# Preparation in four groups of loads, rows of ones by DMA, B and C products in two column groups, values projected last

## What was changed

The loads come in four groups, each with a semaphore of its own (`route_in`, `table_in`, `conv_in_sem`, `rest_in`), and the routing goes first. The ranks within the sorted order come from two products in bf16 and running sums on VectorE, in place of 88 small f32 products. The gathered weights go to other buffers, among them `xT`, so ScalarE waits for their save before the loop. The rows of ones come by DMA instead of GpSimd memsets. B and C of the two halves of the sequence go to partitions 0 to 31 and 32 to 63 of one PSUM bank, in alternating order, and VectorE splits them as 64 rows of 512. The values are projected after all of q and k, and VectorE keeps them after nine of the raw units.

```diff
# loads (sync engine)
-            for dst, src in loads:
-                sp.dma_start(...).then_inc(weights_in.sem, 16)
-            sp.wait_ge(prep_mm.sem, PREP_MM)
-            sp.wait_ge(prep_dve.sem, PREP_DVE)
...
-            sp.dma_start(trig, a["c_trig"]).then_inc(trig_in.sem, 16)
+            load(route_loads, route_in)       # 7 small ones
+            load(table_loads, table_in)       # tok_w (2 MB), emb_T, emb_rows, tok_b
+            load(conv_loads, conv_in_sem)     # conv_in_w, in_w, conv_b, in_b
             sp.wait_ge(ids_clear.sem, 1)
             load_ids(0)
+            load(rest_loads, rest_in)         # the other 21
+            sp.wait_ge(prep_mm.sem, TABLE_MM)
+            sp.dma_start(trig, a["c_trig"]).then_inc(trig_in.sem, 16)
             sp.wait_ge(w_gathered.sem, 16 * SORTED)
-            sp.dma_start(w_sorted[:, 0:EARLY_W * DC * D], w_stream[:, :]).then_inc(w_saved.sem, 16)
-            sp.dma_start(w_sorted[:, EARLY_W * DC * D:], late_w_first).then_inc(w_saved.sem, 16)
-            sp.wait_ge(w_saved.sem, 32)
+            for first, part in ((0, w_stream[:, :]), (EARLY_W, mid_w_first), (EARLY_W + 4, end_w_first[0]),
+                                (EARLY_W + 6, end_w_first[1])):
+                cols = part.shape[-1]
+                sp.dma_start(w_sorted[:, first * DC * D:first * DC * D + cols], part).then_inc(w_saved.sem, 16)
+            sp.wait_ge(w_saved.sem, 16 * 4)
+            sp.wait_ge(prep_mm.sem, PREP_MM)
+            sp.wait_ge(prep_dve.sem, PREP_DVE)
# TensorE's order in the preparation: score, table, rank, convolution
+            pe.wait_ge(prep_act.sem, 1)
+            ... score products ...
+            pe.wait_ge(table_in.sem, 16 * len(table_loads))
+            ... table products ...
+            pe.wait_ge(prep_dve.sem, PREP_ROUTE)
+            mm(ps[:, 7, NT * TILES:2 * NT * TILES], earlier, route_bf, start=True, stop=True)
+            mm(ps[:, 7, 2 * NT * TILES:3 * NT * TILES], all_ones, route_bf, start=True, stop=True)\
+                .then_inc(prep_mm.sem, 1)
+            pe.wait_ge(conv_in_sem.sem, 16 * len(conv_loads))
# ScalarE ahead of the loop
             act.wait_ge(prep_dve.sem, PREP_DVE)
+            act.wait_ge(w_saved.sem, 16 * 4)
# VectorE: order routing, sort, pick_tile, table, bias, skip_diag, neg_a, u_bias; the waits
+            dve.wait_ge(route_in.sem, 16 * len(route_loads))
...
+            dve.wait_ge(rest_in.sem, 16 * len(rest_loads))
# B and C products
-                for half in range(NH):
-                    pe.wait_ge(u_ready.sem, u_ready.at(b, EC * NH - 1 + half))
-                    for e in range(EC):
-                        last = mm(ps[0:2 * NS, 4 + half, :], bc_w[:, e, :],
+                pe.wait_ge(u_ready.sem, u_ready.at(b, EC * NH))
+                alone(pe)
+                for e in range(EC):
+                    for half in range(NH):
+                        last = mm(ps[2 * NS * half:2 * NS * (half + 1), 4, :], bc_w[:, e, :],
                                   u[:, e, half * HALF:(half + 1) * HALF], start=(e == 0), stop=(e == EC - 1))
# the rows of ones
-                for r in range(2):
-                    pool.memset(stack[r][1][STACK:STACK + SHIFT, :, :], 1.0).then_inc(att_set.sem, 1)
...
-                pool.memset(stack[2][1][STACK:STACK + SHIFT, :, :], 1.0).then_inc(att_set.sem, 1)
+                for r in range(2):
+                    sp.dma_start(stack[r][1][STACK:STACK + SHIFT, :, :], a["c_ones"].bitcast(BF16))\
+                      .then_inc(att_in.sem, 16)
...
+                sp.dma_start(stack[2][1][STACK:STACK + SHIFT, :, :], a["c_ones"].bitcast(BF16)).then_inc(ones_in.sem, 16)
# q, k and the values
                 project(0, 0, 0)
                 project(1, 4, 0)
-                pe.wait_ge(qk_turned.sem, qk_turned.at(b, 2))
+                project(2, 0, 2)
+                project(3, 4, 4)
+                pe.wait_ge(qk_turned.sem, qk_turned.at(b, 6))
                 for i in range(NT):
                     for c in range(DC):
                         last = mm(tile_bank(i), xT[:, c, span(i)], w_v[:, c, :], start=(c == 0),
                                   stop=(c == DC - 1))
                 last.then_inc(v_mm.sem, 1)
-                project(2, 4, 4)
-                pe.wait_ge(v_ready.sem, v_ready.at(b, 1))
-                project(3, 0, 6)
                 pe.wait_ge(qk_turned.sem, qk_turned.at(b, 8))
# VectorE among the raw units (VALUES = 8)
-                for unit in FIRST:
+                for k, unit in enumerate(FIRST):
                     side_unit(*unit)
+                    if k == VALUES:
+                        keep_values()
```

More of the change, by code:

```diff
@@ L160, in turn_plan @@
     return plan
+VALUES = 8
 FIRST = [("raw", 0, k) for k in range(RAW)] + [("rows", 0, 0)] + [("raw", 1, k) for k in range(EARLY)]
@@ L203, in build @@
         bc_w = sb("bc_w", [P, EC, 2 * NS])
-        bc_b = sb("bc_b", [2 * NS, 1])
+        bc_b = sb("bc_b", [NH * 2 * NS, 1])
         neg_a = sb("neg_a", [P, NS, EC])
@@ L272, in build @@
         pe_T = buf_u[0:PDIM, 3328:3328 + 512].bitcast(F32)
[L273 to L279, removed]
+        token_rows = xn[:, :, :].rearrange("p i n -> p (i n)")
+        table_f = token_rows[:, 0:1024]
+        table_r = token_rows[:, 1024:2048]
+        sigs_T = buf_y[0:PDIM, 3200:3200 + TILES]
+        sign_T = buf_y[0:PDIM, 3216:3216 + TILES]
+        a_log = buf_y[:, 3232:3232 + NS * EC].rearrange("p (n c) -> p n c", c=EC)
+        route_bf = buf_y[:, 3296:3296 + NT * TILES // 2].bitcast(BF16)
+        so_far = buf_y[:, 3328:3328 + NT * TILES].rearrange("p (i t) -> p i t", t=TILES)
+        earlier = buf_y[:, 2176:2176 + P // 2].bitcast(BF16)
+        all_ones = buf_y[:, 2304:2304 + P // 2].bitcast(BF16)
         place = buf_y[:, 2432:2432 + NT * TILES].rearrange("p (i t) -> p i t", t=TILES)
@@ L314, in build @@
         b_rows = w_stream[:, 0:2 * S].rearrange("p (c s) -> p c s", c=2)
-        bc_full = buf_decay[0:2 * NS, 0:S]
-        bc_rest = buf_decay[0:2 * NS, S:2 * S]
-        bc_part = buf_decay[0:2 * NS, 2 * S:3 * S].bitcast(BF16)
+        bc_full = buf_decay[0:NH * 2 * NS, 0:HALF]
+        bc_rest = buf_decay[0:NH * 2 * NS, S:S + HALF]
+        bc_part = buf_decay[0:NH * 2 * NS, 2 * S:2 * S + HALF].bitcast(BF16).rearrange("p (t s) -> p t s", t=2)
         bc_parts = w_v[0:3 * 2 * NS, :, :].rearrange("p c n -> p (c n)")[:, 0:S // 2].bitcast(BF16)
@@ L343, in build @@
         late_w = buf_delta[:, 0:(SORTED - EARLY_W) * DC * D]
-        late_w_first = buf_decay[:, 0:(SORTED - EARLY_W) * DC * D]
+        mid_w_first = buf_scan[:, 2 * S:4 * S]
+        end_w_first = [xT[:, 0, 1:S + 1], xT[:, 1, 1:DC * D + 1]]
         final_h = w_stream[:, 2 * S:4 * S].rearrange("p (i n) -> p i n", i=NT)
@@ L378, in span @@
             return slice(1 + i * P, 1 + (i + 1) * P)
-        weights_in = signal("weights_in")
+        route_in = signal("route_in")
+        table_in = signal("table_in")
+        conv_in_sem = signal("conv_in_sem")
+        rest_in = signal("rest_in")
         preset = signal("preset")
@@ L465, in build @@
         out_added = signal("out_added", STEPS)
-        att_in = signal("att_in", 16 * 3)
-        att_set = signal("att_set", 4)
+        att_in = signal("att_in", 16 * 5)
+        ones_in = signal("ones_in", 16)
+        att_set = signal("att_set", 1)
         qk_mm = signal("qk_mm", 4)
@@ L493, in build @@
         stored = signal("stored", 16)
[L495 to L506, removed]
-        ]
@@ L508, in build @@
-        ALL_IN = 16 * len(loads)
+        route_loads = [
+            (mask_rows, a["c_mask_rows"].bitcast(BF16)), (pe_full, a["c_pe_T"]), (sigs_T, a["sigs_T"]),
+            (part_index, a["c_part"]), (bias_tile, a["c_bias_tile"]), (b_tiles, a["route_b"]), (vocab_col, a["c_vocab"]),
+        ]
+        table_loads = [
+            (tok_w, a["tok_conv_w"]), (emb_T, a["emb_T"]), (emb_rows[VOCAB:P, :], a["emb_rows"]),
+            (tok_b[VOCAB:P, :], a["tok_conv_b"].partition_broadcast(VOCAB)),
+        ]
@@ new lines, in build @@
+        conv_loads = [(conv_in_w, a["mix_conv_w"]), (in_w, a["in_w"]), (conv_b, a["mix_conv_b"]), (in_b, a["in_b"])]
+        rest_loads = [
+            (bias_f, a["bias"].partition_broadcast(BIAS_ROWS)), (ident, a["c_ident"]), (d_skip, a["d_skip"]),
+            (a_log, a["a_log"]), (norm_w[:, :], a["tok_norm_w"].partition_broadcast(P)),
+            (dt_w, a["dt_w"]), (dt_b, a["dt_b"]), (bc_w, a["bc_w"]), (bc_b, a["bc_b"]),
+            (pick_state, a["c_pick_state"].bitcast(BF16)), (out_w, a["out_w"]), (out_w_turned, a["out_w_turned"]),
+            (gate_w, a["gate_w"]), (gate_b, a["gate_b"]), (g1, a["g1"]), (be1, a["be1"]),
+            (g2, a["g2"].partition_broadcast(P)), (be2, a["be2"]), (w_o, a["w_o"]),
+            (ident_bf, a["c_ident_bf"].bitcast(BF16)), (mask_cols, a["c_mask_cols"].bitcast(BF16)),
+        ]
@@ L527, in _, with load @@
         def _(sp):
-            for dst, src in loads:
```

(142 more changed lines are left out.)

16 lines of the change are left out of this document (5 added, 11 removed).

## The program it belongs to

```python
h = tok(x)                      # embedding, 4-tap convolution, rotation, RMS norm
h = h + attn0(layernorm(h))     # state-space scan:
#   u = silu(conv(x) @ in_w + in_b); delta = softplus(u @ dt_w + dt_b)
#   Bt = u @ Bp_w + Bp_b;  Ct = u @ Cp_w + Cp_b         (16 states each)
#   h_t = exp(delta A) h_{t-1} + (delta u) Bt;  y = h_t . Ct + u Dskip;  out = y @ out_w + out_b
h = h + ffn0(layernorm(h))      # top 2 of 4 experts, each two products with a layer norm
h = h + attn1(layernorm(h))     # causal attention: 16 heads of 16, q and k rotated, W_o
h = h + ffn1(layernorm(h))      # each position is routed to 1 of 8 matrices:
#   scores = pe @ sign(tile_sigs).T; idx = argmax(scores); out = x @ W[idx].T + b[idx]
```

## Where the time went without the edit

| what | value |
|---|---|
| time, median of 3 | 5641.01 us (5640.51 to 5645.55) |
| the profiled execution's own time | 5635.32 us |
| its span | 5633.6 us |
| PE busy | 4594.5 us (82%) |
| DVE busy | 3869.5 us (69%) |
| POOL busy | 2362.7 us (42%) |
| ACT busy | 2136.8 us (38%) |
| DMA, mean over the span | 94 GB/s |
| chain that ended last | PE 41%, issue 17%, POOL 17%, DVE 15% |

### One profiled run, no edit

The page is one execution under the profiler, slowest core; times in us unless marked ns, Lnnn a source line. Parts: engine busy times, 40 slices in busy tenths (PEclk is TensorE's granted clock), DMA queues, the critical chain, the costliest instruction groups (busy, mean ns, idle before and its releaser), DMA issues.

```text
span 5633.6 us, 70424 instructions
## 1 busy us (share of the span) xinstructions
PE 4594.5 (82%) x21145; PEld 2069.0 (37%) x21145; DVE 3869.5 (69%) x6490; ACT 2136.8 (38%) x2850; POOL 2362.7 (42%) x1541
## 2 busy tenths in 40 slices
PE   3878888788887888878887888878888787887886
PEld 2315333163332634226341353415433163331633
DVE  2597655976569774786739875497755976559763
ACT  0253253523444234442435325253253522435233
POOL 2195213941158311773118631195212942149311
PEclk7878899788987889878897789978798788987888
DMA  4242322513134041441224332242322414235042
GB/s 142 105 169 77 72 70 80 174 53 78 61 118 164 32 69 68 140 151 43 41 80 158 122 64 43 80 165 91 72 55 86 172 59 80 62 108 176 32 68 87
DMA packets 187460, 530.56 MB, mean 94 GB/s; under 512 B 22566, under 2 KB 66954, under 8 KB 179658
## 3 DMA queue, kind: packets, MB, share of 16 engines
q1 hardware_dynamic: 178650, 501.57, 29.3%
q0 software_dynamic: 8368, 23.73, 1.3%
HBM read 457.32 MB, written 67.11 MB: 93 GB/s over the span
## 4 chain that ended last, share of the span: by engine, by line
PE 41%; issue 17%; POOL 17%; DVE 15%; DVEq 4%; ACT 3%; DMA 2%; SPq 1%; POOLq 0%; ACTq 0%
POOL buf_scan L725 11%; PE ps L1135 6%; DVE part_max L1810 5%; PE ps L1328 5%; PE ps L1414 4%; PE ps L1361 3%; PE ps L1396 2%; POOL xT L706 2%; PE ps L1089 2%; PE ps L1264 2%; PE ps L1286 2%; DVE buf_du L1699 2%; PE ps L1203 2%; DVE exp_bn L1690 2%; DVEq L1692 1%
## 5 line engine op out<-in xcount | busy, mean ns | idle before, releaser
L725 POOL TENSOR_TENSOR buf_scan<-buf_scan,buf_decay 128x1024 f32<-128x1024 f32 x512 | 1196.1, 2360 | 220.2 <-DVE buf_scan L1675 220.2
L1810 DVE TENSOR_REDUCE part_max<-ps 128x1 f32<-128x512 f32 (+3 forms) x1216 | 729.3, 654 | 194.0 <-PE ps L1364 121.2
L913 ACT ACTIVATE ps<-buf_delta,neg_a 128x1024 f32<-128x1024 f32 x512 | 572.5, 1118 | 680.6 <-DVE buf_scan L1675 676.5
L997 ACT ACTIVATE buf_decay<-ps 128x1024 f32<-128x1024 f32 (+2 forms) x640 | 590.3, 939 | 565.2 <-PE ps L1396 562.6
L1178 PE MATMUL ps<-buf_scan,ident 64*64 64x512 f32 x4096 | 749.0, 814 | 37.1 <-POOL buf_scan L725 36.1
L1168 PE MATMUL ps<-w_v,pick_state 96*128 96x512 bf16 x1024 | 416.0, 498 | 332.9 <-DVE xT L1656 175.1
L782 POOL TENSOR_SCALAR_AFFINE_SELECT buf_decay<-buf_decay 128x256 f32<-128x256 f32 (+1 forms) x384 | 183.7, 483 | 1003.2 <-ACT buf_decay L997 1001.9
L1675 DVE TENSOR_TENSOR_SCAN buf_scan<-ps,xT 128x1024 f32<-128x1024 f32 x256 | 580.2, 2276 | 24.6 <-ACT ps L913 23.1
L1675 DVE TENSOR_TENSOR_SCAN buf_scan<-ps,xn 128x1024 f32<-128x1024 f32 x256 | 580.5, 2275 | 19.1 <-ACT ps L913 15.0
L1168 PEld LDWEIGHTS ps<-w_v,pick_state 96*128 96x128 bf16 x1024 | 68.8, 105 | 923.7 <-DVE xn L1656 372.0
L693 POOL DMA_INDIRECT w_stream<-sorted_out_dram,slot x72 | 68.6, 953 | 739.2 <-DMA sorted_out_dram<-buf_scan 718.1
(11 more groups left out here) (237 smaller groups left out, 7604.1 us busy)
## 6 DMA issues: line engine op xcount, KB each, us to landing
buf_decay<-c_rows_dram SPq DMA_DIRECT2D x512, 512.0 KB, 4.1
qk_parts<-buf_delta SPq DMA_DIRECT2D x32, 768.0 KB, 3.5
buf_u<-qk_parts SPq DMA_DIRECT2D x192, 128.0 KB, 5.6
buf_delta<-in_c_trig SPq DMA_DIRECT2D x9, 2048.0 KB, 9.0
buf_decay<-sorted_h_dram SPq DMA_DIRECT2D x9, 1920.0 KB, 8.0
sorted_out_dram<-buf_scan SPq DMA_DIRECT2D x27, 640.0 KB, 3.3
w_stream<-in_w_moe SPq DMA_DIRECT2D x8, 2048.0 KB, 9.9
w_stream<-w_sorted SPq DMA_DIRECT2D x8, 2048.0 KB, 7.7
```

What stands on the lines that cost most here:

```text
L725: nc.gpsimd.tensor_tensor(scan[:, k % RING, :], scan[:, k % RING, :], c_rows[:, k % RING, :], ALU.mult).then_inc(read_out.sem, 1)
L913: nc.scalar.activation(decay[decay_slot(k)], delta[:, c, :], ACT.Exp, scale=neg_a[:, n, c:c + 1]).then_inc(decay_ready.sem, 1)
L997: nc.scalar.activation(probs_view(n % PROBS, cols, heads), heads_view(2 + 2 * (n % SLOTS), cols, heads), ACT.Exp, scale=float(DH) ** -0.5) ...
L1810: nc.vector.tensor_reduce(part_max[:, i, s0 // HALF, heads[0]:heads[-1] + 1], raw_view(bank, cols, heads), AX_X, ALU.max)\
```

## On the chip

Run time went down by 2.5%.

The changed kernel takes 5498.5 us (median of 4, 5492.3 to 5504.6) against 5642.2 (5640.5 to 5645.6): ratio 0.9745, 95% interval 0.9728 to 0.9761, so 144 us less. The profiled execution took 5492.3 us, the fastest of the four.

The account below looks back on a forecast made before the run. The prediction put the changes on the path in the preparation, once, and in two stretches of each of eight batches: 66 (preparation) + 16 (B and C) + 32 (values) = 114 us less, so 5,527 us, range 5,490 to 5,570.

Parts of the forecast that it names:

- the preparation: Before the loop, once: routing needs only seven small loads, scaled tile near 84 us; gain 72 us, 66 in the sum.
- transfers in each other's way: In the preparation: contention of gathers with the remaining loads may take 5 to 15 us of the 72 us gain.
- ScalarE's new wait for the save of the gathered weights: End of preparation: gathers end near 62 us, the 3.9 MB save takes 13, ScalarE's first squares start near 78.
- the rows of ones were off the path: nothing: GpSimd's memsets of ones in each batch: off the path, so replacing them by DMA gains nothing.
- the values, forecast at 32 us: Each batch, values behind q and k: about 6 us earlier, less a 2.3 us copy; net 4 a batch, 32 in all.
- the strongest way for it to be wrong: Placing transfers hold the first maximum, copy adds 2.3 us a batch, save wait eats preparation's gain: about 5,660; slower: chance 0.03.
- The B and C products, forecast at 16 us: Each batch: sixteen records from 6.98 to 3.5–4.8 us, about 0.7 lost waiting for last u; about 2 a batch.

## Afterwards

### Why the time fell, and where the prediction held and missed

The time forecast was 5,527 us with a range of 5,490 to 5,570, and 5498.5 was measured. The total held, 8.5 us inside the lower end of the range. That is in part luck: the gain was 144 us and not 114, a term that was put at nothing is worth 43, and two of the others came about in another way than argued.

**The main cause is the preparation, and its size was forecast well.** It was forecast to bring the first scaled row tile from 156.2 us to about 84, and the trace has 84.74. The first token product starts at 71.4 us instead of 142.5: 71 of the 144 us. With the new preparation alone the kernel took 5559.9 us, by the ratio 83 us (73 to 93) less than the kernel before, and 70 of these are there at its first token product. The routing no longer waits for all loads and for TensorE's weight products, its ranks come from two products instead of a series that took 19 us on the chain before, and the gathers run beside the other loads; no run takes these apart. The rows of the gathers from the changed kernel (duration min, median, max in ns, then first and last start in us):

```profile
L714 POOL DMA_INDIRECT w_stream<-in_w_route,weight_row x8: 946/1050/1723, 30.9 to 42.2; - x8
...
L714 POOL DMA_INDIRECT xT<-in_w_route,weight_row x3: 946/946/946, 48.4 to 50.9; - x3
```

They start at 30.9 us instead of 102.0, and are all issued in 21 us instead of 27. The forecast took 72 us and deducted 6 for transfers in each other's way. Such delay is there, and on the way that sets the start: the last load landed at 55.8 us, where the kernel before had it at 40.3, as by then the queues had also carried most of the gathers (322 GB/s over the first 55.8 us, against 305 over the first 40 before). The start still gained 71 us, about the 72 without the deduction.

**Missed: what ends the preparation.** The prediction let ScalarE's new wait for the save of the gathered weights (their copy to DRAM) end it. The last parts of that save are issued from 61.5 to 63.6 us and transfers of that tensor land at most 9.7 us after issue, so by 73.3:

```profile
L581 SPq DMA_DIRECT2D w_sorted<-xT x2: 1257/1696/2135, 61.5 to 63.6; - x2
...
DMA to landing us min/median/max: 6.7/8.8/9.7
```

ScalarE's first square starts at 75.37 us, behind the sum that VectorE makes of the first token product:

```profile
75.37 0.42 ACT L865 ACTIVATE buf_du<-xn 128x256 f32<-128x256 f32 x1 [8.93 <-DVE xn L1633]
```

What the start does wait for is the last of the 21 remaining loads, on the chain until 55.8 us, and then 14 us of VectorE's work: what needs these loads (the bias in three bf16 parts, the skip diagonal) and its matching of the words. In the kernel with the new preparation alone the chain leads from the same load over ScalarE's copies to the rest of TensorE's weight products, 56.1 to 70.2 us, so two ways of almost the same length begin at that load. The save was some 2 us from holding the start. That the tile came at the time forecast, by a way that was not the one argued, is luck.

**Missed: "the rows of ones were off the path: nothing."** This step failed: the rows of ones are the second largest part. With the memsets put back on GpSimd the kernel took 5548.5 us, 43 us (27 to 59) more than the changed one. The memsets began right behind the last mixing product, beside VectorE's layer norm: two f32 writes from SBUF to SBUF, 0.73 us together without them, then took 6.40 and ended only with the second memset. The same memsets moved behind the layer norm cost nothing (5496.0 us), and without them in the layer norm the stretch from the last mixing product to the first expert product takes 9.6 us instead of 14.9 in every batch. That nothing waits for a memset doesn't say what it runs beside; the slow writes stood in the trace of the kernel before. By the Trainium skill, "SBUF — State Buffer", section "SBUF: two separate sides", VectorE in a two-port mode and GpSimd share a port pair as "an exclusive lock, not a bandwidth split", and whoever comes second waits for the whole instruction. The trace agrees in the waiting: the first write, begun 0.9 us into a memset of 3.51, ended with it, 0.15 us behind. The second write starts about 0.1 us ahead of its memset by the profile and is held all the same, so starts this close don't tell who came first. That these writes ran in that mode is argued from the Trainium skill; no row shows it.

**Missed in its mechanism: the values, forecast at 32 us.** The argument was that the values, moved behind the q and k products, fill the time of VectorE's last rotation and split, 6 us, and that VectorE's copy of them costs 2.3. With the values back between the second and third product the kernel took 5523.7 us, 28 us (12 to 43) more, so the size lies near the forecast, but neither figure shows. The first maximum moved by 1.1 us between the traces of this kernel and the changed one, and by about 2 over the traces of all the kernels timed; the copy has no visible cost. The reason is the transfers that place the q and k parts. In the kernel before they ended almost as late as VectorE: in the second batch the twelfth was issued at 1311.0 us and landed at most 9.4 later, at 1320.4, and the first raw score, behind VectorE's rotation, starts at 1320.75:

```profile
1320.75 0.61 PE L1361 MATMUL ps<-buf_u 96*128 96x128 bf16 x4 [2.58 <-DVE buf_decay L1788]
```

That is 46.1 us behind the first q product. With the values moved VectorE is done earlier, but TensorE then waits 7.7 us for the placing transfers, and the first raw score comes 45.7 us behind the first q product. The prediction had named this as the strongest way for it to be wrong. With lighter placing transfers (one head of four, the rest zeros) the wait fell to 1.1 us, the first maximum came 6.3 us earlier and the kernel took 5437.6. The 2 us a batch make some 16 of the 28 us, an estimate from the traces; whether the order is worth more than that stays open.

**The B and C products, forecast at 16 us: seen in the trace, not in the times.** In two column groups their sixteen records took 3.63 us instead of 6.98, 0.87 went to the wait for the last u, and the first scan came 2.2 us earlier in a batch, as forecast. With the old products put back alone the kernel took 5505.1 us, 2 us more by the ratios, give or take 13, which is little for the 18 that its trace shows.

Put back or kept alone, one at a time, the four parts come to 83 + 43 + 28 + 2 = 156 us against 144 measured together, which their intervals allow.

### What to carry to other kernels

Ask of every GpSimd instruction that nothing waits for what VectorE does in that same stretch: a small memset can cost most of its length there and nothing ten microseconds later. When work is moved into a gap, look for what would end the gap next, here transfers that had landed only just ahead of VectorE's last step. In a preparation, load what the longest chain needs first, and then read which load or which engine ends it: here it was the last load and the work that needs it, neither the routing's chain nor the new wait.

### What the runs showed of the hardware

A memset of 3 partitions by 4096 bf16 took GpSimd 3.51 us, longer than one of 128 by 2304 f32 (2.02 us), and held VectorE's writes from SBUF to SBUF on 128 partitions until it ended: 2.74 and 3.74 us instead of 0.41. VectorE's writes that read PSUM (two in 0.99 us) took the same time beside these memsets and without them. A collision of the same look is left in the changed kernel: beside an addition by GpSimd two writes of the next layer norm took 1.68 us instead of 0.73. No run takes it away.

```profile
1181.60 1.68 DVE L1583 TENSOR_SCALAR xn<-h,mv,rstd 128x256 f32<-128x256 f32 x2
...
1181.83 1.30 POOL L772 TENSOR_TENSOR h<-h,buf_du 128x512 f32<-128x512 f32 x1
```

The gathers, issued while the loads were running, were issued no more slowly: 21 us for the fifteen issues at 295 to 369 GB/s in all, against 27 in the kernel before. But each took 9.4 us (median) from issue to landing instead of 4.1, and the last of the loads beside them landed 15.5 us later than before.
